# Compact context spread on the chip, ternary weights by a multiply-add and Sign, and a new order of the projections and values

**Profiler page.** One profiled execution on the slowest core, in us unless ns is written; L12 is line 12 of the kernel. 1 busy time (PEld: TensorE's weight loads), 2 busy tenths in 40 slices (PEclk: granted clock), 3 DMA queues, 4 the chain that ended last, 5 costly groups with the idle time before them and its releaser, 6 DMA issues.

```text
span 83.3 us, 1459 instructions; the slowest of 8 cores (80.8 to 83.3 us)
## 1 busy us (share of the span) xinstructions
PE 70.7 (85%) x563; PEld 57.3 (69%) x563; DVE 36.6 (44%) x101; ACT 34.0 (41%) x77; POOL 10.8 (13%) x28
## 2 busy tenths in 40 slices
PE   4909767958499949995899999999999999999970
PEld 4708566836499939974778966676868677779840
DVE  0220499599615996350039557522225042223020
ACT  6002076435640492536957134506155242634300
POOL 7020600535614500000000200000000000000000
PEclk9999999996557999999999999999999999999999
DMA  1969999999999999999995000000000000000001
GB/s 15 167 182 347 327 314 296 332 325 313 335 347 334 342 337 335 359 322 347 359 314 237 23 4 0 0 0 0 0 0 0 8 0 0 0 0 0 0 0 63
DMA packets 3318, 13.93 MB, mean 167 GB/s; under 512 B 496, under 2 KB 880, under 8 KB 2544
## 3 DMA queue, kind: packets, MB, share of 16 engines
q1 hardware_dynamic: 3312, 13.84, 51.7%
HBM read 13.71 MB, written 0.13 MB: 166 GB/s over the span
## 4 chain that ended last, share of the span: by engine, by line
PE 61%; DVE 16%; DMA 9%; issue 5%; ACT 4%; POOL 2%; SPq 1%
PE ps L940 24%; PE ps L966 12%; DMA lags<-in_lags 9%; DVE weighed_s L543 6%; PE ps L817 5%; PE ps L736 4%; PE ps L956 3%; ACT pexp L461 2%; PE ps L883 2%; DVE tern L563 2%; DVE below L561 2%; PE ps L839 2%; PE ps L871 2%; PE ps L858 1%; DVE wf L554 1%
## 5 line engine op out<-in xcount | busy, mean ns | idle before, releaser
L940 PE MATMUL ps<-wpair,xr 128*128 128x352 f32 x64 | 20.2, 461 | 0.0
L940 PEld LDWEIGHTS ps<-wpair,xr 128*128 128x128 f32 x64 | 11.6, 190 | 5.3
L736 PE MATMUL ps<-ones 128*128 128x128 f32 x74 | 12.1, 317 | 1.1 <-DVE ones L566 1.1
L736 PEld LDWEIGHTS ps<-ones 128*128 128x128 f32 x74 | 11.2, 229 | 1.1 <-DVE ones L566 1.1
L966 PE MATMUL ps<-wpair,gt 128*128 128x256 f32 x44 | 10.8, 379 | 0.0
L966 PEld LDWEIGHTS ps<-wpair,gt 128*128 128x128 f32 x44 | 8.2, 190 | 2.0
L693 DVE TENSOR_TENSOR pr<-ps,s 128x352 f32<-128x352 f32 x8 | 4.2, 525 | 10.2 <-PE ps L940 10.2
L485 ACT ACTIVATE sg<-pr,rs3sq 128x352 f32<-128x352 f32 x8 | 4.7, 589 | 8.1 <-DVE pr L693 8.1
L703 DVE TENSOR_TENSOR gg<-sg,prob 128x352 f32<-128x352 f32 x8 | 4.2, 525 | 7.0 <-ACT sg L485 6.9
L543 DVE TENSOR_TENSOR weighed_s<-ps,lags 128x1024 f32<-128x1024 f32 (+7 forms) x8 | 5.4, 749 | 4.0 <-POOL lags L368 4.0
L394 ACT ACTIVATE tern<-wf 128x682 fp32r<-128x682 f32 (+1 forms) x6 | 4.7, 795 | 3.4 <-DMA wf<-in_w 3.4
(11 more groups left out here) (143 smaller groups left out, 96.4 us busy)
## 6 DMA issues: line engine op xcount, KB each, us to landing
wpair<-in_pairs SPq DMA_DIRECT2D x6, 1088.0 KB, 24.6
wpair<-in_pairs SPq DMA_DIRECT2D x2, 960.0 KB, 19.2
wf<-in_w SPq DMA_DIRECT2D x4, 341.0 KB, 8.6
wf<-in_w SPq DMA_DIRECT2D x2, 384.0 KB, 11.7
ctxp<-in_wkv SPq DMA_DIRECT2D x1, 640.0 KB, 10.6
wshared<-in_shared SPq DMA_DIRECT2D x1, 608.0 KB, 31.7
lags<-in_lags SPq DMA_DIRECT2D x1, 576.0 KB, 7.2
kbd<-in_apart SPq DMA_DIRECT2D x1, 320.0 KB, 7.5
```

What stands on the lines that cost most here:

```text
L736: nc.tensor.matmul(ps[:, bank, 0:cols].rearrange("p (r n) -> p r n", n=P), ones, ones.unsqueeze(1).broadcast_to([P, cols // P, P]), start= ...
L940: last = nc.tensor.matmul(hbank(c, w)[:, 0:HE if c == SHARED else C2], a, b, start=n == 0, stop=n == len(terms[w]) - 1)
```

**Timings so far.**

| | us |
|---|---|
| median of 3 runs (85.37 to 93.24) | 85.64 |
| the profiled execution's own time | 85.15 |
| its span on the slowest core, core 6 | 83.3 |
| spans of the 8 cores | 80.8 to 83.3 |
| PE busy | 70.7 (85%) |
| DVE (VectorE) busy | 36.6 (44%) |
| ACT (ScalarE) busy | 34.0 (41%) |
| POOL (GpSimd) busy | 10.8 (13%) |

**Reference program.**

```python
x = x + jnp.tanh(g_xattn[0]) * _L0_xattn_ref(ctx_2048, ctx_2048, _layernorm(x), ssm_kernel, D, 8)
x = x + jnp.tanh(g_ffn[0]) * _L0_ffn_ref(_layernorm(x), w1, w3, w2)
x = x + jnp.tanh(g_xattn[1]) * _L1_xattn_ref(_layernorm(x), ctx_2048, Wq, Wk, Wv)
x = x + jnp.tanh(g_ffn[1]) * _L1_ffn_ref(_layernorm(x), gate_w, gate_b, ...)

def _L0_xattn_ref(k, v, q, ssm_kernel, D, head_dim):     # k is v; B=1, 16 heads of 8, L=256
    kv = jnp.einsum('bhil,bhjl->bijhl', k_, v_)
    y = irfft(rfft(kv, n=2 * L) * rfft(ssm_kernel, n=2 * L))[..., :L]   # causal convolution along l
    out = y + kv * D[None, None, None, :, None]
    return jnp.einsum('bijhl,bhil->bjhl', out, q_)       # then reshaped to [B, 128, L]

def _L0_ffn_ref(x, w1, w3, w2):                          # 256 -> 682 -> 256
    def ternary_quant(w):
        s = jnp.mean(jnp.abs(w))
        return jnp.clip(jnp.round(w / s), -1.0, 1.0) * s
    g = jax.nn.silu(x @ ternary_quant(w1).T) * (x @ ternary_quant(w3).T)
    return g @ ternary_quant(w2).T

# _L1_xattn_ref: attention with 32 heads of 8, keys and values from the context, RMS norm
#   of each head of q and k, softmax over 128 context rows
# _L1_ffn_ref: 16 routed experts of 176, top 4 of sigmoid(logits) + gate_b, all computed,
#   plus one shared expert
```

**Change tried.** The context comes compact (128 x 256, in the `pack` input, with four selecting columns `sel`), and ScalarE, GpSimd and VectorE write its four copies into the block diagonal `kbd`, each multiplied by its column. The values of the first four blocks are turned in one go, the other four in another; the batches of scores stay 1, 2 and 5 blocks. A half of a ternary weight is now `w * inv + ROUND` (by GpSimd or VectorE), then ScalarE's `Sign` of that minus ROUND; only the second half of w3 still takes the two comparisons. The statistics of x1 come from VectorE's `bn_stats` in place of ScalarE's square. The key and value projections and the key transposes stand elsewhere in TensorE's order, w2 is loaded before the projections' weights, the counts of `keep_warm` differ, and the first three pieces of attention's values are multiplied before the last scores. The diff, cut to its core:

```diff
-            sp.dma_start(pk[:, 0:PK_FIRST], pack[:, 0:PK_FIRST]).then_inc(s_x, 16)
-            sp.dma_start(kbd[:, 0:KB_FIRST], kbd_in[:, 0:KB_FIRST]).then_inc(s_kbd, 16)
+            sp.dma_start(pk[:, 0:PK_CTX], pack[:, 0:PK_CTX]).then_inc(s_x, 16)
+            sp.dma_start(pk[:, PK_CTX:PK_GATES], pack[:, PK_CTX:PK_GATES]).then_inc(s_ctx, 16)
             sp.dma_start(lags, toe_in).then_inc(s_toe, 16)
-            sp.dma_start(kbd[:, KB_FIRST:], kbd_in[:, KB_FIRST:]).then_inc(s_kbd2, 16)
             load_ternary(0, 0)
             load_ternary(0, 1)
-            sp.dma_start(pk[:, PK_FIRST:], pack[:, PK_FIRST:]).then_inc(s_pack, 16)
+            sp.dma_start(pk[:, PK_GATES:], pack[:, PK_GATES:]).then_inc(s_pack, 16)
             load_ternary(1, 0)
             load_ternary(1, 1)
-            sp.dma_start(ctxp, wkv_in).then_inc(s_wkv, 16)
             load_ternary(2, 0)
             load_ternary(2, 1)
+            sp.dma_start(ctxp, wkv_in).then_inc(s_wkv, 16)
             load_pair(0)
...
-            def to_units(w):
+            def units(w, h):
 
                 pool.wait_ge(inv_ready, w + 1)
-                a = wraw[w][:, half_of(w, 0)]
-                nc.gpsimd.tensor_scalar(a, a, inv[:, w:w + 1], ROUND, ALU.mult, ALU.add).then_inc(pool_units, 1)
-
-            def ternary(w):
-
-                pool.wait_ge(clamped, w + 1)
-                a = half_of(w, 0)
-                nc.gpsimd.tensor_scalar(tern[w][:, a], wraw[w][:, a], 1.0, -ROUND, ALU.mult, ALU.add).then_inc(tern_pool, 1)
+                pool.wait_ge(s_ffn[w][h], 16)
+                a = wraw[w][:, half_of(w, h)]
+                nc.gpsimd.tensor_scalar(a, a, inv[:, w:w + 1], ROUND, ALU.mult, ALU.add).then_inc(units_pool, 1)
 
             nc.gpsimd.memset(kz, 0.0).then_inc(kz_zero, 1)
             rsqrt(0, 1)
+            pool.wait_ge(s_ctx, 16)
+            nc.gpsimd.tensor_scalar(spread_to(2), ctx_blocks, sel[:, 2:3], 0.0, ALU.mult, ALU.add).then_inc(spread_pool, 1)
             pool.wait_ge(s_toe, 16)
             nc.gpsimd.tensor_tensor(toe[:, :, 0:SB], toe[:, :, 0:SB], diag, ALU.add).then_inc(diag_added, 1)
             nc.gpsimd.memset(vz, 0.0).then_inc(vz_zero, 1)
@@ -371,21 +377,21 @@
             for r in range(VS):
                 last = nc.gpsimd.memset(vz.rearrange("p (g j) c -> p g j c", j=4)[:, r:PIECES_A:VS, :, VW * r + AD], 1.0)
             last.then_inc(vz_ones, 1)
...
-            to_units(0)
-            ternary(0)
-            to_units(1)
-            ternary(1)
+            units(0, 0)
+            units(1, 0)
             rsqrt(1, 2)
             pool.wait_ge(conv_done, 1)
             nc.gpsimd.memset(gg_s[:, HE:SDB * P], 0.0).then_inc(pads_set, 1)
             nc.gpsimd.memset(g[:, HID:HB * P], 0.0).then_inc(g_pad, 1)
-            to_units(2)
-            ternary(2)
+            units(2, 1)
             rsqrt(3, 3)
...
+            act.wait_ge(s_ctx, 16)
+            for h in range(2):
+                nc.scalar.activation(spread_to(h), ctx_blocks, ACT.Copy, scale=sel[:, h:h + 1]).then_inc(spread_act, 1)
             act.wait_ge(vT_done, 1)
             nc.scalar.copy(vbd[:, 0:KB_FIRST], ps[:, V0_BANK, 0:KB_FIRST]).then_inc(v_ready, 1)
 
@@ -399,19 +405,24 @@
             act.wait_ge(s_pack, 16)
             nc.scalar.activation(tgate, gates, ACT.Tanh).then_inc(tg_ready, 1)
             act.wait_ge(vT_done, 2)
-            nc.scalar.copy(vbd[:, KB_FIRST:KB_FIRST + 4 * P], ps[:, V0_BANK, 0:4 * P])
-            nc.scalar.copy(vbd[:, KB_FIRST + 4 * P:], ps[:, V1_BANK, 0:NB * P - KB_FIRST - 4 * P]).then_inc(v_ready, 1)
+            nc.scalar.copy(vbd[:, KB_FIRST:], ps[:, V1_BANK, 0:NB * P - KB_FIRST]).then_inc(v_ready, 1)
             magnitudes(1, 0)
             magnitudes(1, 1)
-            act.wait_ge(kproj_done, 1)
-            nc.scalar.activation(ksq, ps[:, K_BANK, 0:D], ACT.Square)
-            nc.scalar.copy(kraw, ps[:, K_BANK, 0:D]).then_inc(k_taken, 1)
-
+
+            def signs(w, h):
+
+                nc.scalar.activation(tern[w][:, half_of(w, h)], wraw[w][:, half_of(w, h)], ACT.Sign, bias=unround).then_inc(signs_done, 1)
+
+            act.wait_ge(round_set, 1)
+            act.wait_ge(units_pool, 1)
+            signs(0, 0)
+            act.wait_ge(units_dve, 1)
+            signs(0, 1)
             act.wait_ge(xcT_done, 1)
             nc.scalar.copy(xh1, two(T_BANK)).then_inc(xh1_done, 1)
-            act.wait_ge(xc_ready, 2)
-            nc.scalar.activation(xsq, xc[1], ACT.Square, accum_out=ssq).then_inc(ssq_done, 1)
             magnitudes(2, 0)
+            act.wait_ge(units_pool, 2)
+            signs(1, 0)
             magnitudes(2, 1)
             act.wait_ge(rs1_ready, 1)
             act.wait_ge(conv_done, 1)
@@ -421,19 +432,28 @@
 
             def keys_from(c):
                 act.wait_ge(kT_done, c + 1)
-                nc.scalar.copy(keys[:, c], ps[:, c, :].rearrange("p (j m) -> p j m", j=4)).then_inc(keys_taken, 1)
-
+                nc.scalar.copy(keys[:, c], ps[:, KT_BANKS[c], :].rearrange("p (j m) -> p j m", j=4)).then_inc(keys_taken, 1)
+
+            act.wait_ge(units_dve, 2)
+            signs(2, 0)
             half = HB // 2
             for i in range(2):
                 act.wait_ge(gT_done, i + 1)
                 nc.scalar.copy(gh_f[:, half * i:half * (i + 1), :],
                                ps[:, 6 + i, 0:half * P].rearrange("p (j t) -> p j t", j=half)).then_inc(gh_done, 1)
+            act.wait_ge(units_pool, 3)
+            signs(2, 1)
...
+            def weigh_first():
+
+                dve.wait_ge(s_toe, 16)
+                nc.vector.tensor_tensor(weighed(0)[:, :, SB:], scored(0)[:, :, SB:], toe[:, :, SB:WIDTHS[0]], ALU.mult)
+                dve.wait_ge(diag_added, 1)
+                nc.vector.tensor_tensor(weighed(0)[:, :, 0:SB], scored(0)[:, :, 0:SB], toe[:, :, 0:SB], ALU.mult).then_inc(conv_weighed, 1)
+
             def weigh(b):
                 nc.vector.tensor_tensor(weighed(b), scored(b), toe[:, :, 0:WIDTHS[b]], ALU.mult).then_inc(conv_weighed, 1)
 
             def inverse(w):
                 dve.wait_ge(asum_done, w + 1)
-                nc.vector.reciprocal(inv[:, w:w + 1], ps[:, SUM_BANK, w:w + 1]).then_inc(inv_ready, 1)
-                nc.vector.tensor_tensor(scales[:, w, :], ps[:, SUM_BANK, w:w + 1].broadcast_to([P, 3]), kvec,
-                                        ALU.mult).then_inc(mean_ready, 1)
-
-            def clamp(w):
-                dve.wait_ge(pool_units, w + 1)
-                a = wraw[w][:, half_of(w, 0)]
-                nc.vector.tensor_scalar(a, a, ROUND + 1.0, ROUND - 1.0, ALU.min, ALU.max).then_inc(clamped, 1)
-
-            def masks(w):
-
+                nc.vector.scalar_tensor_tensor(scales[:, w, :], ps[:, SUM_BANK, 2 * w:2 * w + 1].broadcast_to([P, 3]),
+                                               ps[:, SUM_BANK, 2 * w + 1:2 * w + 2], kvec, ALU.add, ALU.mult).then_inc(mean_ready, 1)
                 dve.wait_ge(mean_ready, w + 1)
+                nc.vector.reciprocal(inv[:, w:w + 1], mean(w)).then_inc(inv_ready, 1)
+
+            def units(w, h):
+
+                dve.wait_ge(inv_ready, w + 1)
+                dve.wait_ge(s_ffn[w][h], 16)
+                a = wraw[w][:, half_of(w, h)]
+                nc.vector.tensor_scalar(a, a, inv[:, w:w + 1], ROUND, ALU.mult, ALU.add).then_inc(units_dve, 1)
+
+            def below_mask(w):
+
                 dve.wait_ge(s_ffn[w][1], 16)
+                nc.vector.tensor_scalar(below, wraw[w][:, half_of(w, 1)], scales[:, w, 2:3], None, ALU.is_lt).then_inc(mask_lo, 1)
+
+            def ternary_high(w):
+
+                dve.wait_ge(mask_lo, 1)
                 b = half_of(w, 1)
-                nc.vector.tensor_scalar(below[w], wraw[w][:, b], scales[:, w, 2:3], None, ALU.is_lt).then_inc(mask_lo, 1)
-                dve.wait_ge(mask_lo, w + 1)
-                nc.vector.scalar_tensor_tensor(tern[w][:, b], wraw[w][:, b], scales[:, w, 1:2], below[w], ALU.is_gt,
+                nc.vector.scalar_tensor_tensor(tern[w][:, b], wraw[w][:, b], scales[:, w, 1:2], below, ALU.is_gt,
                                                ALU.subtract).then_inc(tern_dve, 1)
 
...
             nc.vector.tensor_scalar(var[0], mv[0][:, 1:2], LN_EPS, None, ALU.add).then_inc(var_ready, 1)
+            dve.wait_ge(s_ctx, 16)
+            nc.vector.tensor_scalar(spread_to(CG - 1), ctx_blocks, sel[:, CG - 1:CG], None, ALU.mult).then_inc(spread_dve, 1)
             dve.wait_ge(rstd_ready, 1)
             nc.vector.tensor_scalar(xc[0], x0, mv[0][:, 0:1], rstd[0], ALU.subtract, ALU.mult).then_inc(xc_ready, 1)
-            dve.wait_ge(diag_added, 1)
             for i, (b0, b1) in enumerate(BATCHES):
                 dve.wait_ge(conv_scored, i + 1)
-                for b in range(b0, b1):
-                    weigh(b)
-                if i == 1:
-                    dve.wait_ge(consts_set, 1)
-                if i == 2:
-                    inverse(0)
-            clamp(0)
-            masks(0)
```

(168 more changed lines are left out.)

77 lines of the change are left out of this document (45 added, 32 removed).

**After the run.** Change in run time: -7.0%.

The changed kernel takes 79.44 us (median of 4 runs, 78.72 to 83.83; the kernel before took 85.5 us beside it). It takes 0.930 of the time before, 95% interval 0.924 to 0.935.

The account below looks back on a forecast made before the run. From 47.4 us PE's expert products bound the kernel, unchanged; before them a serial chain leaning on VectorE. Terms 3.2 + 3.2 - 0.2 = 6.2 us took 85.6 to 79.4 us, range 77.2 to 82.4.

Parts of the forecast that it names:

- Up to x1: Serial chain before x1: clamp and masks of w1 leave VectorE, one multiply-add of about 0.5 us comes; 3.2 us gained.
- From x1 to the end of the down product: Ternary network: signs on ScalarE at 0.8 us a half, one pair of masks left; 10.6 us for 13.8, 3.2 gained.
- Spreading the context hides behind the lags DMA: Start of the kernel: writing the context's copies on the chip hides behind the lags transfer, with no term in the sum.
- Early values: Attention: multiplying values early gains an estimated 0.5 us.
- ScalarE's table load: Attention: the load, now behind the key's square and copy, holds xr2 by about 0.5 us.
- key copies: Attention: the copies of the key cost 0.2 us.
- The other side: Up to the queries: ScalarE queues, PE keeps half clock, hand-overs add half a microsecond each; 86.5 us, chance of slower 0.02.

**Why the prediction was right, and where its steps were not.**

The prediction said 79.4 us and 79.44 was measured. Direction and main mechanism were right; that the sum came out so closely was luck, because errors in its terms cancelled. It added 3.2 us up to x1, 3.2 us from x1 to x2, and -0.2 us for the rest; core 0 of each kernel, at full speed, gained 4.1, 1.8 and 0.3 us, and the slowest cores gained 2.3, 3.7 and 0.3. (x1, x2 and x3 are the rows after the convolution, the ternary network and attention.)

The main cause of the gain is that VectorE no longer makes the ternary weights in front of x1 and of xl, the rest that is left when x1 is rounded to xh for the ternary products. With the ternary halves alone put back, the changed kernel took 83.96 us: 4.9 of its 6.0 us were gone. A part of the 4.9 us is that the old halves fit the new order badly (x1 to x2 took 12.8 us at full speed, 12.0 in the kernel before). And the removal pays only beside another part of the change. The new ternary halves alone in the kernel before gave 0.996 of its time, and together with the path of attention's key (its projection, square, copy and scaling) moved out of the way 0.972 (82.57 us). The key's path was not moved by itself, but all of the change without the new ternary halves, the key's path and the compact context among it, gave only 0.988. The rest of the change, from 82.6 to 79 us, is for the greater part the compact context: with the context again from the host the changed kernel took 81.59 us, 2.5 us more. What the other 1.1 us come from was not tested.

Point by point:

- **Up to x1, 3.2 us forecast** (0.5 us as the weighings no longer wait for GpSimd, 2.7 us as clamp and masks leave VectorE). Measured 4.1 us on a full-speed core (17.51 to 13.42), of which 2.7 us lie behind the last weighing, as forecast, and 1.4 us ahead of its end. It was 2.3 us from slowest core to slowest core (18.19 to 15.88), because the slowest core after had its gathers at half speed. The mechanism was as described: clamp and masks left, one multiply-add came. It cost 0.87 us instead of 0.5 while GpSimd was at work, which on the slowest core was hidden, as x1 waited there for the gathers.
- **From x1 to the end of the down product, 13.8 to 10.6 us forecast.** Taken to the start of x2 it became 10.1 to 10.4 us on all cores. The starting value was a slow core's; at full speed the kernel before took 12.0 us, so the operations were worth 1.8 us there and the half clock the other part. And removing VectorE's work was not enough to get it: the step missed that the scaled key stood in VectorE's order ahead of x2 and waited for ScalarE's Sign, 1.28 us of table load, Ln and Exp, and that this chain would end later. With the ternary halves alone changed, x2 began 1.26 us after its last input, as VectorE still waited for the key, and x1 to x2 stayed at 12.1 us; with the key's path moved as well it was 10.3.
- **"Spreading the context hides behind the lags DMA", priced at nothing.** This is the step that failed. The spreading did hide (on core 0 it ended at 5.27 us, and the first weighing waited for the lags until 6.9), but the compact context was worth 2.5 us, for which the sum had no term: the first weighing starts at 6.9 to 8.2 us instead of 8.7 to 9.4, and seven of eight cores gather at full speed instead of five. With the host context in the changed kernel it was four of eight. Between cores that gather at full speed the two differ by 1.8 us of span, so most of it is what lands earlier.
- **Early values +0.5, ScalarE's table load -0.5, key copies -0.2.** From x2 to the experts it took 14.92 us after 15.21 on the full-speed cores: 0.3 us gained where 0.2 us of loss was forecast. No run changes one part alone, but the same rows of core 0 give their sizes. From the end of the last exponential to x3 it took 1.76 us after 2.04, so the early values gave 0.3. The table load held nothing: ScalarE's copy of xr2, the transposed x2, began 1.41 us after x2, before 1.54. From the query's square to the first exponential it took 3.44 us after 3.39, which leaves the key copies at about 0.05.
- **The other side: work queued on ScalarE in program order and a half clock up to the queries, 86.5 us.** The queueing did come in the kernel that had the new ternary halves alone: 85.56 us, with xh behind the key's copy and kz waiting for the Sign; a half clock up to the queries did not (a mean granted clock of 0.958 on one core, 1.00 on seven, with slow gathers on four). In the full change the key's path stands elsewhere, and the queueing did not come.

The ScalarE page of the Trainium skill ("ScalarE: Activation LUTs", section "What ACT_TABLE_LOAD costs") gives about 1.28 us for the load and 1.38 us more for a drain at each switch. The trace agrees with the first: the load took 1.28 us. It shows no second part, as the load that began at 25.86 was followed by Ln at 27.15 in the run with the ternary halves alone.

**What to carry to other kernels.**

An engine in program order turns work without haste into work on the path as soon as what it waits for grows: before moving work to an idle engine, look up who waits for the last item in that engine's queue, and what stands behind the waiter. A change can be worth nothing alone and much beside another (0.996 and 0.972 here), so a part should be judged by taking it out of the whole as well as by adding it to the start. Where the slowest of eight cores is the metric, read the same stretch on several cores first: a term taken from the slowest core holds that core's clock as well, and fewer bytes ahead of the first products can be worth more than the work that unpacks them: here 2.5 us, while the unpacking hid behind another transfer.

**What the runs showed of the hardware that was not expected.**

- **Half-speed products with a granted clock of 1.00.** In the run with the ternary halves alone the gathers of core 0 took 4.07 us, twice the 2.17 us of cores 1 and 3, while its windows read full clock. Timeline of PE, core 0:

```profile
14.74 4.07 PE L772 MATMUL ps<-weighed_s,vbd 128*32 128x256 f32 x64 [0.15 <-ACT vbd L397]
```

The windows of the same core (the last three numbers are clock, DMA share and GB/s):

```profile
15.00:18.00 3.00, 3.00 (x44) 1.84 (x40) 0.95 (x5) 2.58 (x6) 1.23 (x1) 1.00 1.02 307
```

The products just ahead on core 0 were slow too (five transposes in 1.33 us, 0.77 on core 1). The durations, at the level of 1.2 in place of 2.4 GHz, and not the clock column decide here; a clock of 1.00 in a list of cores is no proof of full speed. The page "TensorE: Matmul & The Clock Gate" of the Trainium skill, section "Seeing it yourself", warns that trace events of the clock gate on trn2 have been unreliable; this trace agrees.

- **The same comparison of 128x682 took 1.30 us beside GpSimd and 0.92 us alone.** In the kernel before it ran from 16.21 on core 0 with GpSimd busy from 15.78 for 1.02 us. In the kernel with the new ternary halves alone GpSimd was idle meanwhile on all cores, and it took 0.92 us (core 3, from 18.82). On core 0 of the changed kernel it took 0.92 us too, and GpSimd's power of 128x1, issued 0.13 us after it, took 1.20 us instead of 0.56. Timeline of DVE, core 0 of the kernel before:

```profile
16.21 1.30 DVE L563 SCALAR_TENSOR_TENSOR tern<-wf,scales,below 128x682 fp32r<-128x682 f32 x1
```

Core 0 of the changed kernel:

```profile
15.95 0.92 DVE L593 SCALAR_TENSOR_TENSOR tern<-wf,scales,below 128x682 fp32r<-128x682 f32 x1
```

Timeline of POOL on that core:

```profile
16.08 1.20 POOL L360 TENSOR_TENSOR rstd<-var,nhalf 128x1 f32<-128x1 f32 x1
```

On these cores whoever came second paid. On core 3 of the changed kernel neither did: the power began at 16.21 and took 0.55 us, the comparison at 16.23 and took 0.92. The page "SBUF — State Buffer" of the Trainium skill, section "SBUF: two separate sides", describes a port pair that the two engines share and that one holds for a whole instruction, among others when VectorE reads two SBUF tensors; the rows of core 0 agree with it, and those of core 3 do not, as far as starts 0.02 us apart can be trusted. Part of what the change saved is that one such comparison is left of three.
